# A recommendation kernel: the output tower cut into tiles of 128 samples, and first-layer matmuls regrouped within a step

**Profile.** One profiled execution on the slowest core, in us unless ns is written; L12 is line 12 of the kernel. 1 busy time (PEld: TensorE's weight loads), 2 busy tenths in 40 slices (PEclk: granted clock), 3 DMA queues, 4 the chain that ended last, 5 costly groups with the idle time before them and its releaser, 6 DMA issues.

```text
span 631.0 us, 8822 instructions
## 1 busy us (share of the span) xinstructions
PE 597.0 (95%) x3210; PEld 255.0 (40%) x3210; DVE 590.6 (94%) x293; ACT 335.0 (53%) x599; POOL 438.3 (69%) x351
## 2 busy tenths in 40 slices
PE   7888988899999899999999999999999999998988
PEld 6755333333333334333333333333333333333355
DVE  5689999899999999999999999999999999999874
ACT  0345544566545456665555556666555555666242
POOL 7777888888888878888888888887883355320020
DMA  8587593248433644348433744347432724300000
GB/s 297 133 288 249 149 323 123 102 105 288 148 107 93 223 140 156 136 107 279 138 113 91 237 139 155 136 116 271 152 113 73 253 111 151 133 1 1 1 2 1
DMA packets 49054, 92.01 MB, mean 146 GB/s; under 512 B 12865, under 2 KB 35857, under 8 KB 40818
## 3 DMA queue, kind: packets, MB, share of 16 engines
q1 hardware_dynamic: 39554, 88.61, 41.4%
q0 software_dynamic: 7584, 1.96, 2.7%
q10 hardware_dynamic: 1872, 0.88, 0.6%
HBM read 81.70 MB, written 9.70 MB: 145 GB/s over the span
## 4 chain that ended last, share of the span: by engine, by line
PE 63%; POOL 16%; DMA 5%; issue 5%; DVE 5%; SPq 3%; ACT 1%; ACTq 0%; POOLq 0%; DVEq 0%
PE acc_l L860 47%; PE acc_l L845 8%; POOL rows L441 8%; POOL z L496 6%; DVE z L732 3%; PE turned L818 2%; DMA wheel<-lines 2%; PE turned L822 2%; POOL zacc L456 2%; SPq L322 2%; DMA x<-wheel 2%; PE acc_l L871 1%; DMA xb<-pack 1%; DVE rows L706 1%; SPq L366 1%
## 5 line engine op out<-in xcount | busy, mean ns | idle before, releaser
L732 DVE TENSOR_TENSOR z<-xb,xk 128x2048 f32<-128x2048 f32 x256 | 565.0, 2279 | 21.5 <-PE acc_l L860 12.4
L860 PE MATMUL acc_l<-z,w_sb 128*64 128x512 f32 x1920 | 435.6, 595 | 9.5 <-DVE z L732 8.3
L441 POOL DMA_INDIRECT rows<-tbl,ids_sb x224 | 216.1, 965 | 68.5 <-issue 66.8
L860 PEld LDWEIGHTS acc_l<-z,w_sb 128*64 128x64 f32 x1920 | 140.5, 137 | 244.6 <-issue 240.4
L496 POOL TENSOR_TENSOR z<-x,xb 128x2048 f32<-128x2048 f32 x29 | 132.5, 4569 | 43.2 <-DMA xb<-wheel 42.8
L561 ACT ACTIVATE xk<-r 32x512 f32<-32x512 f32 x256 | 151.6, 592 | 18.7 <-DVE z L732 14.9
L543 ACT ACTIVATE r<-acc_l 64x256 f32<-64x256 f32 x72 | 27.2, 377 | 184.0 <-PE acc_l L845 177.9
L845 PE MATMUL acc_l<-z,w_sb 128*64 128x256 f32 (+1 forms) x640 | 86.5, 384 | 9.2 <-POOL z L496 5.2
L557 ACT ACTIVATE xk<-r 64x512 f32<-64x512 f32 x128 | 76.2, 596 | 6.0 <-DVE z L732 3.5
L845 PEld LDWEIGHTS acc_l<-z,w_sb 128*64 128x64 f32 (+1 forms) x640 | 44.5, 135 | 74.8 <-issue 61.5
L456 POOL TENSOR_TENSOR zacc<-zacc,r 128x512 f32<-128x512 f32 (+1 forms) x31 | 39.6, 1279 | 42.2 <-ACT r L547 33.8
(11 more groups left out here) (67 smaller groups left out, 140.4 us busy)
## 6 DMA issues: line engine op xcount, KB each, us to landing
xb<-wheel SPq DMA_DIRECT2D x63, 1024.0 KB, 5.0
x<-wheel SPq DMA_DIRECT2D x124, 64.0 KB
rows<-tbl,ids_sb POOLq DMA_INDIRECT x237
wheel<-lines SPq DMA_DIRECT2D x12, 160.0 KB
wheel<-lines SPq DMA_DIRECT2D x7, 256.0 KB
wheel<-lines SPq DMA_DIRECT2D x7, 192.0 KB
wheel<-lines SPq DMA_DIRECT2D x6, 224.0 KB
xb<-pack SPq DMA_DIRECT2D x1, 1152.0 KB, 10.1
```

Source lines behind the costliest of these rows:

```text
L441: pool.indirect_dma_start(out=rows[:, tile % 2, n, :], out_offset=None, in_=tables[n], in_offset=bass.IndirectOffsetOnAxis(ap=ids_sb[:, n: ...
L732: nc.vector.tensor_tensor(z[:, n, g % 2, :, :], xb[:, s, v0:v0 + GROUP, :], xk[n][:, u, :].unsqueeze(1).broadcast_to([P128, GROUP, COLS]), ...
L860: last = nc.tensor.matmul(acc[bank][HID * n:HID * (n + 1), :], weights[n][:, k, :], z[:, n, g % 2, v, :], start=k == 0, stop=k == 2 * MT - 1)
```

**Starting point.**

| what | value |
|---|---|
| time, median of 3 runs | 634.67 us (633.84 to 635.31) |
| the profiled execution's own time | 632.85 us |
| its span | 631.0 us |
| PE busy | 597.0 us (95%) |
| DVE busy | 590.6 us (94%) |
| POOL busy | 438.3 us (69%) |
| ACT busy | 335.0 us (53%) |
| DVE idle before its products z (L732) | 21.5 us, of it 12.4 us released by PE L860 |
| granted TensorE clock | 1.00 in every stretch looked at |

**Task.**

```python
e = stack([tbl_n[ids[:, n]] for n in range(32)], axis=1)     # 1024 x 32 x 16
x0 = xk = e
outs = []
for W in (W0, W1, W2):                                       # 32 x (32 or 64) x 64
    xk = relu(einsum('bmd,bhd,mhk->bkd', x0, xk, W))
    outs.append(sum(xk, axis=2))                             # 1024 x 64
z = concatenate(outs, axis=1)                                # 1024 x 192
h = concatenate([z, dense_ctx], axis=1)                      # 1024 x 208
h = maximum(h @ W_top1 + b_top1, 0.0)                        # 1024 x 512
h = maximum(h @ W_top2 + b_top2, 0.0)                        # 1024 x 256
y = h @ W_top3                                               # 1024 x 1
```

**Change tried.**

1. The tower works on tiles of 128 samples. Its units for tiles 0 to 5 stand in front of group 3 of steps 4*tile+10 to 4*tile+13, those of tile 6 in steps 34, 35 and 36. A unit of the first tower matrix makes two of the four output blocks, a unit of the second one block; each is four matmuls of 128 columns, where it was two of 256.
2. The gathers issued are eight in each step; before, they were nine in the steps of pairs 7 to 10.
3. L1 stands in two parts, two weight tiles in front of group 1 and three in front of group 2. Before, from step 8 on, it stood in three parts in front of groups 0, 1 and 2 (two, two and one tile), and up to step 7 as a whole in front of group 2. Steps 12, 16, ... keep the three parts; steps up to 4 and step 6 keep the whole.
4. In the last two pairs the third layer's products of groups 2 and 3 go to the buffers of the second layer, which is finished by then.

```diff
-PART = 2 * P128
-PARTS = [(0, PART), (PART, PART), (2 * PART, PART), (3 * PART, P128)]
 def tower_schedule():
     plan = {}
-    for c in range(3):
-        first = 8 * c + 14
-        for m in range(M1):
-            plan[first + m, 3] = (1, c, m, 0, 2)
-        if c < 2:
-            for i in range(2 * M2):
-                plan[first + M1 + i, 3] = (2, c, i // 2, 2 * (i % 2), 2)
+    for tile in range(TILES - 1):
+        first = PPT * tile + 10
+        units = [(1, tile, (0, 1)), (1, tile, (2, 3)), (2, tile, (0,)), (2, tile, (1,))]
+        if tile < TILES - 2:
+            places = [(first + i, 3) for i in range(4)]
         else:
-            for i in range(2 * M2):
-                plan[first + M1, i] = (2, c, i // 2, 2 * (i % 2), 2)
-    plan[PAIRS + 3, 1] = (1, 3, None, 0, 2)
-    plan[PAIRS + 4, 1] = (2, 3, None, 0, M1)
+            places = [(PAIRS + 2, 1), (PAIRS + 2, 3), (PAIRS + 3, 2), (PAIRS + 4, 1)]
+        plan.update(zip(places, units))
     return plan
-GATHERS = {DVE_PAIRS: TPC + 4} | {t: TPC + 1 for t in range(2 * PPT - 1, 3 * PPT - 1)}
+GATHERS = {DVE_PAIRS: TPC + 4}
...
+        def l1_parts(p):
+            if p <= PPT or p == PPT + 2:
+                return {2: range(L1_TILES)}
+            if p < 3 * PPT or p % PPT:
+                return {1: range(2), 2: range(2, L1_TILES)}
+            return {g: range(2 * g, min(2 * g + 2, L1_TILES)) for g in range(GROUPS - 1)}
+
+        def z_side(n, t, g):
+            return 0 if n == 1 and t >= PAIRS - 2 and g > 1 else n
...
-                wait(dve, z_used[n], GROUPS * t + g - 1)
-                nc.vector.tensor_tensor(z[:, n, g % 2, :, :], xb[:, s, v0:v0 + GROUP, :],
+                if t < PAIRS - 2 or n == 0:
+                    wait(dve, z_used[n], GROUPS * t + g - 1)
+                elif t == PAIRS - 2:
+                    if g < 2:
+                        dve.wait_ge(z_used[1], GROUPS * t + g - 1)
+                    else:
+                        dve.wait_ge(z_used[0], GROUPS * PAIRS)
+                else:
+                    dve.wait_ge(z_used[1], GROUPS * (t - 1) + g + 1)
+                nc.vector.tensor_tensor(z[:, z_side(n, t, g), g % 2, :, :], xb[:, s, v0:v0 + GROUP, :],
...
+                for i, m in enumerate(ms):
+                    for k in range(2 if layer == 1 else M1):
+                        if layer == 1:
+                            rows_k = P128 if k == 0 else HID + DIM
+                            weight, data = wt1_sb[0:rows_k, k, bass.ts(m, P128)], zsum[k][0:rows_k, cols]
                         else:
-                            rows_k = P128 if k == 0 else HID + DIM
-                            last = nc.tensor.matmul(out, wt1_sb[0:rows_k, k, ms], zsum[k][0:rows_k, cols],
-                                                    start=k == 0, stop=k == 1)
-                if layer == 1 or k0 + ks == M1:
-                    last.then_inc(part_done, 1)
+                            weight, data = wt2_sb[:, k, bass.ts(m, P128)], h1[:, k, :]
+                        last = nc.tensor.matmul(turned[:, bass.ts(i, P128)], weight, data, start=k == 0,
+                                                stop=k == (2 if layer == 1 else M1) - 1)
+                last.then_inc(part_done, 1)
...
                 for g in range(GROUPS):
-                    if p < 2 * PPT:
-                        if g == 2:
-                            layer1(p - 2, j % 2)
-                    elif g < GROUPS - 1 and in_range(p - 2):
-                        layer1(p - 2, j % 2, range(2 * g, min(2 * g + 2, L1_TILES)))
+                    if g in l1_parts(p) and in_range(p - 2):
+                        layer1(p - 2, j % 2, l1_parts(p)[g])
```

More of the change, by code:

```diff
@@ L146, in build_program @@
         z = sb("z", [P128, 2, 2, GROUP, COLS])
-        h1 = sb("h1", [P128, M1, PART])
+        h1 = sb("h1", [P128, M1, P128])
         h2 = sb("h2", [P128, M2, BATCH])
@@ L206, in build_program @@
         h2_last = [xk[1][:, 1, 0:P128], acc1[:, 0:P128]]
-        y_early = [acc[1][0:1, 0:2 * PART], acc[1][QUAD:QUAD + 1, 0:PART + P128]]
+        y_early = [acc[1][0:1, :], acc[1][QUAD:QUAD + 1, 0:BATCH - P128 - COLS]]
         y_last = acc[0][0:1, 0:P128]
@@ L269, in parts_ended @@
         def parts_ended(p, g):
-            return sum(1 for at, (layer, c, m, k0, ks) in TOWER.items()
-                       if at < (p, g) and (layer == 1 or k0 + ks == M1))
+            return sum(1 for at in TOWER if at < (p, g))
+        def l1_parts(p):
[6 more added lines that the diff above has]
+            return 0 if n == 1 and t >= PAIRS - 2 and g > 1 else n
         def steps(step, first=0):
@@ L565, in tower_out @@
             def tower_out(p, g):
[L567 to L570, removed]
+                layer, tile, ms = TOWER[p, g]
                 act.wait_ge(part_done, parts_ended(p, g) + 1)
-                if layer == 1 and c == 0 and m == 0:
+                if layer == 1 and tile == 0:
                     act.wait_ge(tower_loaded, 16 * 7)
[L574 to L581, removed]
+                for i, m in enumerate(ms):
+                    out, bias = ((h1[:, m, :], bt1_sb) if layer == 1 else (h2[:, m, bass.ts(tile, P128)], bt2_sb))
+                    last = nc.scalar.activation(out, turned[:, bass.ts(i, P128)], ACT.Relu, bias=bias[:, m:m + 1])
                 last.then_inc(part_ready, 1)
@@ L588, in step @@
                 t1, t2 = p - 2, p - 4
-                for g in range(GROUPS):
-                    if (p - 1, g) in TOWER and p - 1 < PAIRS + 3:
-                        tower_out(p - 1, g)
+                if p <= PAIRS + 2 and (p - 1, 3) in TOWER:
+                    tower_out(p - 1, 3)
                 if turn_in(p):
@@ L603, in step @@
                     spread(1, t2, j, 0)
+                if p == PAIRS + 2:
+                    tower_out(p, 1)
                 if in_range(t1):
@@ L609, in step @@
                     squares(p - 1)
-                if p >= PAIRS + 3 and (p, 1) in TOWER:
-                    tower_out(p, 1)
+                if p >= PAIRS + 2:
+                    for g in range(2, GROUPS) if p == PAIRS + 2 else range(GROUPS):
+                        if (p, g) in TOWER:
+                            tower_out(p, g)
                 t = p - 3
@@ L655, in _ @@
                 act.wait_ge(h1_done, m + 1)
-                nc.scalar.activation(h1[:, m, 0:P128], h1_last[m], ACT.Relu, bias=bt1_sb[:, m:m + 1]).then_inc(h1_ready, 1)
+                nc.scalar.activation(h1[:, m, :], h1_last[m], ACT.Relu, bias=bt1_sb[:, m:m + 1]).then_inc(h1_ready, 1)
             for m in range(M2):
@@ L791, in _ @@
             dve.wait_ge(y_done, 2)
-            nc.vector.tensor_copy(y_sb[:, 0:2 * PART], y_early[0]).then_inc(y_ready, 1)
-            nc.vector.tensor_copy(y_sb[:, 2 * PART:BATCH - P128], y_early[1]).then_inc(y_ready, 1)
+            nc.vector.tensor_copy(y_sb[:, 0:COLS], y_early[0]).then_inc(y_ready, 1)
+            nc.vector.tensor_copy(y_sb[:, COLS:BATCH - P128], y_early[1]).then_inc(y_ready, 1)
         @block.tensor
@@ L800, in tower @@
             def tower(p, g):
[L802 to L805, removed]
+                layer, tile, ms = TOWER[p, g]
+                cols = bass.ts(tile, P128)
+                if layer == 1 and ms[0] == 0:
                     for n in range(2):
-                        pe.wait_ge(summed[n], SUMS * (first + width) // P128)
-                    if c == 0:
+                        pe.wait_ge(summed[n], SUMS * (tile + 1))
+                    if tile == 0:
@@ L809, in tower @@
                         pe.wait_ge(tower_loaded, 16 * 7)
[L810 to L819, removed]
-                        else:
-                            rows_k = P128 if k == 0 else HID + DIM
-                            last = nc.tensor.matmul(out, wt1_sb[0:rows_k, k, ms], zsum[k][0:rows_k, cols],
-                                                    start=k == 0, stop=k == 1)
@@ L824, in tower @@
-                if layer == 1 or k0 + ks == M1:
-                    last.then_inc(part_done, 1)
+                wait(pe, part_ready, parts_ended(p, g))
+                pe.wait_ge(lines_ready, min(p // PPT, TILES - 1) + 1)
+                for i, m in enumerate(ms):
+                    for k in range(2 if layer == 1 else M1):
+                        if layer == 1:
+                            rows_k = P128 if k == 0 else HID + DIM
+                            weight, data = wt1_sb[0:rows_k, k, bass.ts(m, P128)], zsum[k][0:rows_k, cols]
+                        else:
+                            weight, data = wt2_sb[:, k, bass.ts(m, P128)], h1[:, k, :]
+                        last = nc.tensor.matmul(turned[:, bass.ts(i, P128)], weight, data, start=k == 0,
+                                                stop=k == (2 if layer == 1 else M1) - 1)
@@ L871, in one_layer @@
                         last = nc.tensor.matmul(acc[bank][HID * c:HID * (c + 1), 0:CHUNK], weights[n][:, k, :],
```

(6 more changed lines are left out.)

**Effect.** New time over old: 1.0075, so slower.

| | before | after |
|---|---|---|
| time, median of 7 runs | 633.05 us (631.54 to 635.31) | 638.18 us (636.28 to 640.18) |
| ratio after / before | | 1.0075, 95% interval 1.0057 to 1.0093 |
| the profiled execution's own time | 632.85 us | 639.37 us |
| its span | 631.0 us | 636.5 us |
| PE busy | 597.0 us | 605.0 us |

What follows compares the result with a forecast made beforehand. DVE was taken to set the pace, 17.6 us a step, with only its waits for PE changeable: 634.67 - 7 (end) - 1.6 - 1 + 0.8 (start) + 2.5 (middle) = 628.4 us, between 624.5 and 632.5.

Steps and rivals of the forecast that it cites:

- the last steps: Steps 34 and 35 and the last pairs: smaller tower units and twice the buffers cut DVE's waits, 7 us off.
- the start: Early steps: 1.6 us off for steps 5 and 7, about 1 us off for fewer gathers, 0.8 us more for step 8.
- the ordinary steps in the middle: Three L1 tiles before group 2 make it about 5.1 us; 0.13 us on each of 19 steps, 2.5 us more.
- The way to a slower kernel: Groups 2 and 3: buffers don't absorb crowding, DVE waits 0.45 us in 19 steps, 8.6 us, start gives nothing: 636.3 us.
- L1's new places in steps 5 and 7: Start: they get rid of most of DVE's idle time of 1.0 us in 18, 1.6 us off.
- earlier products of GpSimd: Start: issuing fewer gathers brings GpSimd's products earlier, about 1 us off.
- 0.8 us for step 8: Start, step 8: three L1 tiles and the turn now stand before one group, 0.8 us more.

**Why the prediction was wrong.**

Forecast were 628.4 us, 0.99 of before, with 0.86 for faster; measured were 638.18 us against 633.05 us, slower by 0.75%. Three things were counted: the last steps, the start, and the ordinary steps in the middle.

**The main cause.** In each ordinary step (one in which no new tile is turned) the first layer's matmuls, L1, now put three weight tiles before group 2, and the tower puts a unit before group 3 right behind. With L1 put back into three parts in the ordinary steps from step 9 on, and all else as in the change, the kernel took 627.94 us, ratio 0.9901 to before, where the whole change has 1.0075. That is 1.74%, 10 to 11 us, for this one placing; between the traces it is 9.9 us over 19 steps. With nothing but L1's new places put into the kernel before, it took 644.95 us against 634.34 us. DVE may be at most two groups ahead of PE, since each layer has two buffers. It delivers a group every 4.40 us; PE starts the two crowded groups 5.02 and 4.67 us after the ones ahead of them, so it falls 0.89 us behind, and DVE finds its buffers still in use, twice a step. Later in the same step PE, with nothing before group 0, catches up and waits for DVE: two groups in a row took it 7.40 us, where they take 7.09 us without a wait. Neither engine is full, and both lose. A step takes 18.09 us instead of 17.6 us, and that is the length of a ring through both engines: two products and their handover 4.64 us, the two crowded intervals 5.02 and 4.67 us, then 3.76 us until group 3 is used up and DVE may write into its buffers again. With the old intervals the ring would take 17.34 us, and DVE's own 17.6 us would set the pace. With the same two parts moved one group earlier, away from the tower unit, four steps took 71.34 us instead of 72.27 us; in three parts 70.64 us.

**The step that failed: the middle.** The prediction saw this crowding and its direction, and priced it at 0.13 us a step, 2.5 us in all, "turn steps, as crowded, cost DVE only 0.13 us". Two things were wrong in it. Turn steps were not as crowded. In the trace of the kernel before, group 2 of such a step starts 4.69 us after group 1, since the four transposes of a turn take only 0.58 us:

```profile
339.00 3.60 PE L860 MATMUL acc_l<-z,w_sb 128*64 128x512 f32 x16
342.53 0.65 PE L845 MATMUL acc_l<-z,w_sb 32*64 32x256 f32 x4
343.11 0.66 PE L882 MATMUL turned<-ident,rows_t 128*128 128x128 f32 x4
343.69 3.65 PE L860 MATMUL acc_l<-z,w_sb 128*64 128x512 f32 x16
```

With three L1 tiles it is 5.02 us. Over DVE's 4.40 us that is an excess of 0.29 us against 0.62 us. And the idle time was taken as the whole price of a wait. A wait of 0.16 us costs 0.25 us: 18.09 us less 8 x 2.198 us is 0.51 us for two. DVE's products take 2.28 us each but follow one another every 2.20 us, and a product that comes behind a wait has no such overlap. The Trainium skill, "VectorE: DVE Perf Modes", section "The DRAIN you can't avoid", says that after each operation the pipeline is flushed, and that a next one that is not held starts before that is over. The rows of unbroken runs agree: each product starts 0.08 us before the end of the one ahead. In place of 2.5 us the middle cost about 10 us by itself. The way to a slower kernel that the prediction named, 0.45 us in each of 19 steps and 636.3 us in all, was this mechanism and nearly this size (0.5 us a step measured); slower in all had been given a chance of 0.08.

**The start, in the wrong direction.** The prediction took 1.6 us off for L1's new places in steps 5 and 7, 1 us off for earlier products of GpSimd, and added 0.8 us for step 8. With L1's new places kept in steps 5, 7 and 8 alone the kernel took 627.94 us (627.60 to 628.25), with L1 wholly as before 625.53 us (625.24 to 626.08): they cost 2.4 us. Two steps of the forecast failed. First, the gain of step 7 came (17.84 us instead of 18.70), but step 5 lost more than that: its first L1 tiles now stand one group earlier, and PE waited there for GpSimd's product, 1.19 us in the trace of the change and 1.20 and 2.47 us in two of the three others with these places. The prediction had no term for this wait. Second, in step 8 PE has to wait for the gathers of the next tile, whose time GpSimd sets: a trace that came into step 5 3.65 us earlier than another started this turn at the same moment (130.97 and 131.00 us). In the trace of the change PE had no work for 2.0 us ahead of that turn, and then the granted clock was 0.57 for 4 us, near the lower of its two levels (1.2 of 2.4 GHz). So it was, at 0.60 to 0.69, in the three other kernels with these places, with 1.64 to 1.98 us of idle time ahead of the turn; in the traces of before and of L1 wholly as before, with 1.10 and 0.83 us, it stayed at 1.00. The Trainium skill, "TensorE: Matmul & The Clock Gate", section "What's actually happening", says that the clock is gated by how busy the engine has been recently; these rows agree. The length of one idle time does not decide it: 2.35 us of it in step 8 of the kernel before (116.70 to 119.05 us) and 2.47 us in step 5 of another were followed by 1.00. The two groups behind the turn took 1.7 us more at the lower clock (8.78 us instead of 7.09), which is the whole difference between the traces of these two kernels. What makes PE's idle time ahead of the turn longer stays open, as the traces also differ in when they came into step 5; no run isolated it, nor whether eight gathers instead of nine give anything.

**The end, right in direction and size.** For the last steps, with smaller tower units and twice the buffers for the last products, 7 us off were forecast. The last 12 products took 28.5 us instead of 34.95 us, 6.5 us less, and in all four kernels with the new last steps the last seven products are one unbroken run, and so are the seven ahead of them. The parts fell out a little otherwise than forecast: a wait of 1.95 us stays between the two sevens, a wait of 1.51 us that the forecast had not counted went, and PE did not end sooner after the last product (10.5 us, and 10.4 us before), so the closeness of the sum is in part luck. How much of it comes from the small tower units and how much from the extra buffers was not separated. Left with L1 as before, the rest of the change makes the kernel 1.4% faster (ratio 0.9861), 6.5 us of that in the end and, by the two traces, 1.9 us between step 9 and the last steps, where waits of 0.38, 1.20 and 0.36 us for PE are gone or smaller.

**What to carry to other kernels.**

Where two engines run at nearly the same pace through two buffers, it is not the sum of the work in a step that counts but how late any group, and the next one behind it, can get: add up the intervals of neighbouring groups against the partner's pace before moving a small piece of work, and spread such pieces evenly. When a price is borrowed from a step that looks alike, read that step's own intervals first. A piece of work that is moved earlier may have to wait for its own input, as L1 in step 5 did for GpSimd's product. Time gained ahead of a point that something else sets (here the gathers ahead of a turn) is lost there, and an idle TensorE may cost more than its idle time.

**What the runs showed of the hardware that was not expected.**

- Four f32 transposes of 128x128 took 0.58 us together (343.11 to 343.69 us), 0.15 us each, one record for each, where an f32 matmul with 128 columns showed as two records, took 0.22 to 0.32 us from start to start, and the tower unit of four of them pushed the next group back by about 1.1 us.
- The rows that the turn of step 8 needs were copied 1.4 to 1.6 us after GpSimd had ended the last gather of that tile, in all six traces (128.68 and 130.28 us in one of them). So it was the place of the last four gathers in GpSimd's order, behind a product and its sums, that made them late.
- The granted clock fell to 0.57 to 0.69 for 4 us behind 1.64 to 2.01 us without work ahead of the turn of step 8, in four traces, and stayed at 1.00 behind idle times of 2.35 and 2.47 us elsewhere. Two traces also had it at 0.50 for 4 us in the start, at 44 to 48 and 56 to 60 us; these came into step 5 at 60.8 and 62.0 us, the others at 57.2 to 59.3 us.
- A wait of 0.16 us on DVE cost 0.25 us, because the overlap of two products was lost too.
